# Rotary attention: the order in which blocks of weighted keys are multiplied with the values

### What does this kernel compute?

```python
def attention_fwd(x, wq, wk, wv, wo, n_heads=32):      # T = 1024, C = 512, hd = 16
    xq, xk, xv = project(x)                            # x @ w.T, reshaped to heads
    xq, xk = rotary_pos_emb(xq), rotary_pos_emb(xk)
    scores = jnp.einsum('bqhd,bkhd->bhqk', xq, xk) * scale
    scores = jnp.where(causal[None, None], scores, NEG_INF)
    probs = softmax(scores, axis=-1)
    out = jnp.einsum('bhqk,bkhd->bqhd', probs, xv).reshape(B, T, C)
    return out @ wo.T
...
x = x + attention_fwd(layernorm(x), wq, wk, wv, wo)
```

### What was edited?

Before, block n of a set is multiplied n steps after the set is due. After, all blocks of the set are multiplied in the step in which it is due, one behind the other. The sets "edge" have three blocks (512, 384 and 128 query columns), "full" two (512 each) and "rest" one (256 columns). The matmuls, their operands and their order within a set stay.

```diff
                 for gg in range(NGA):
                     for k in range(SETS):
-                        n = tau - (S * gg + A_SET_END[k] + 2)
-                        if 0 <= n < len(blocks_a(k)):
-                            mix(gg, k, n)
+                        if tau == S * gg + A_SET_END[k] + 2:
+                            for n in range(len(blocks_a(k))):
+                                mix(gg, k, n)
```

### What does the profiler show before the change?

How to read it: one execution, slowest core, us unless ns; L and a number is a source line. 1 busy time by engine, 2 the same in 40 slices (tenths; PEclk the granted TensorE clock), 3 DMA queues, 4 the chain that set the end, 5 groups by cost and what they waited for, 6 DMA issues and landing times. The chain is left out here.

```text
span 1666.8 us, 25633 instructions
## 1 busy us (share of the span) xinstructions
PE 1535.4 (92%) x9096; PEld 1186.6 (71%) x9096; DVE 1132.0 (68%) x2845; ACT 827.7 (50%) x2104; POOL 392.8 (24%) x356
## 2 busy tenths in 40 slices
PE   2895999999798799999999999999999999999969
PEld 2772444444487688888888888888888888888757
DVE  6546777774376577677677677677767767767745
ACT  2451455656433455555555555556455555555521
POOL 4100100001253231322323133133133133131130
PEclk9996899999999899999999999999999999999979
DMA  3143533321110100100100010010010010000011
GB/s 144 36 117 90 72 43 40 40 39 53 38 33 1 38 24 4 39 10 17 33 7 26 1 39 26 1 39 26 1 38 26 1 39 17 10 1 1 1 45 52
DMA packets 42656, 54.56 MB, mean 33 GB/s; under 512 B 6304, under 2 KB 24992, under 8 KB 42528
## 3 DMA queue, kind: packets, MB, share of 16 engines
q1 hardware_dynamic: 41568, 52.52, 12.7%
q10 hardware_dynamic: 960, 0.39, 0.1%
HBM read 44.31 MB, written 8.39 MB: 32 GB/s over the span
## 5 line engine op out<-in xcount | busy, mean ns | idle before, releaser
L1653 ACT ACTIVATE prob<-prob,ab_neg_max 128x128 f32<-128x128 f32 (+7 forms) x256 | 201.5, 787 | 252.5 <-DVE ab_neg_max L1760 251.5
L1777 DVE TENSOR_TENSOR ab_pt_l<-ps,ab_pt_h 128x512 fp32r<-128x512 f32 x288 | 197.8, 687 | 73.8 <-ACT ab_pt_h L1681 72.9
L1681 ACT CAST ab_pt_h<-ps 128x512 fp32r<-128x512 f32 x288 | 171.5, 597 | 111.9 <-PE ps L1566 111.2
L1760 DVE CUSTOM_DVE_ANT_0 prob<-ps,rel 128x512 f32<-128x512 f32 (+3 forms) x256 | 150.3, 587 | 107.1 <-PE ps L52 106.4
L989 DVE TENSOR_REDUCE ra_part_max<-ps 128x1 f32<-128x128 f32 (+1 forms) x336 | 164.8, 550 | 50.3 <-PE ps L889 32.6
L50 PE MATMUL ps<-ab_w_h,ab_xt_h 128*128 128x512 f32 (+1 forms) x512 | 186.5, 364 | 6.8 <-DVE ab_v_l L1797 6.3
L1566 PE MATMUL ps<-ident,prob 128*128 128x128 f32 x1152 | 173.5, 273 | 5.8 <-DVE ab_qt_l L1769 4.5
L52 PE MATMUL ps<-ab_w_h,ab_xt_l 128*128 128x512 f32 (+1 forms) x512 | 174.1, 340 | 0.0
L51 PE MATMUL ps<-ab_w_l,ab_xt_h 128*128 128x512 f32 (+1 forms) x512 | 173.6, 339 | 0.0
L1785 DVE TENSOR_SCALAR prob<-prob,ab_recip 128x128 f32<-128x128 f32 (+7 forms) x256 | 166.5, 650 | 9.1
L1566 PEld LDWEIGHTS ps<-ident,prob 128*128 128x128 f32 x1152 | 138.1, 140 | 27.4 <-DVE ab_qt_l L1769 5.8
(11 more groups left out here) (252 smaller groups left out, 3499.7 us busy)
## 6 DMA issues: line engine op xcount, KB each, us to landing
f_raw<-in_wqkv SPq DMA_DIRECT2D x32, 384.0 KB, 3.7
f_raw<-in_wbo SPq DMA_DIRECT2D x32, 256.0 KB, 2.6
ra_first_rows<-in_wa SPq DMA_DIRECT2D x4, 768.0 KB, 9.7
parts<-pa_stage SPq DMA_DIRECT2D x12, 256.0 KB, 3.4
parts<-f_raw SPq DMA_DIRECT2D x12, 256.0 KB, 3.2
ra_q_st<-parts SPq DMA_DIRECT2D x24, 128.0 KB, 6.0
ra_k_st<-parts SPq DMA_DIRECT2D x24, 128.0 KB, 6.3
ra_first_rows<-parts SPq DMA_DIRECT2D x24, 128.0 KB, 6.2
```

What stands on the lines that cost most here:

```text
L1653: act.activation(prob[:, t % 2, h, 0:w], prob[:, t % 2, h, 0:w], ACT.Exp, bias=neg_max[:, t % 2, h, pieces_per_head(t % NT) - 1:pieces_per ...
L1681: act.copy(pt_h[:, n % PT, :], ring_bank("p", u, j)).then_inc(pt_high, 1)
L1760: dve.tensor_tensor_reduce(out=prob[:, t % 2, h, k0:k1], in0=ps[:, n % 2, a:b], in1=const["rel"][:, SLIDE - i * P + k0:SLIDE - i * P + k1] ...
L1777: dve.tensor_tensor(pt_l[:, n % PT, :], ring_bank("p", u, j), pt_h[:, n % PT, :].bitcast(F32), ALU.subtract).then_inc(emptied, 1)
```

### How long did it take before?

| | us |
|---|---|
| median of three runs | 1669.45 |
| lowest and highest | 1667.99, 1669.5 |
| profiled execution | 1668.87 |
| its span | 1666.8 |
| TensorE busy in the span | 1535.4 (92%) |
| VectorE busy | 1132.0 (68%) |
| ScalarE busy | 827.7 (50%) |

### What did the forecast say?

TensorE and VectorE were taken to set the pace in turns; losses of 0.3 and 0.4 made 0.7 us a group, about 5 us over seven groups, the last group evening out: 1674 us, between 1666 and 1680.

### What happened to the run time?

Run time went up by 0.56%.

| | us |
|---|---|
| median before (six runs) | 1667.78 (1666.15 to 1669.5) |
| median after (six runs) | 1677.07 (1676.41 to 1679.15) |
| ratio after to before | 1.0056, 95% interval 1.0043 to 1.0069 |
| span of the profiled execution, before and after | 1666.8 and 1674.8 |

What follows compares the result with a forecast made beforehand.

Steps and rivals of the forecast that it cites:

- the two kinds of wait: In groups with pieces: VectorE idle during merged runs, 0.3 us a group, and step 14's scores waiting for ScalarE, 0.4 us.
- Step 14's wait for the exponential: Mix moved ahead of step 12's scores delays the exponential 0.85 us, to near 296.9; step 14's scores lose 0.4 us.
- VectorE's starvation: At three merged places a group, VectorE's gaps become 1.94 us against 1.82: 0.1 us lost each, 0.3 a group.
- The saved start of a run: Each run costs about 0.2 us beyond its columns; four fewer a group save up to 0.8 us, 6 over 8 groups.
- The sum for a group with pieces: VectorE's and step 14's losses together: 0.7 us a group, about 5 us for the seven groups with pieces.
- The last group: Group without pieces, paced by TensorE and ScalarE in turn: adds a few tenths of a us, which its tail gives back.
- The way to the other side: VectorE's waits overlap the burst better, TensorE alone sets the pace, most saved starts come through: 1665 us; chance of faster 0.17.

### Why the forecast held in direction and was too small

The forecast was slower, at even odds, by some 4.5 us (1674 against 1669.45, the median of three); the kernel became 9.3 us slower. The direction and the two kinds of wait were right, the size was half.

The words first: a mix is TensorE's multiplication of one block of weighted keys with the values, a run is mixes one behind the other, pieces are the scores of the next group, of which VectorE takes the maxima out of three PSUM banks, and the period is the time from one group of heads, 20 steps, to the next.

The main cause: mixes are the work with which TensorE fills the steps in which another engine is the slower one, and the change takes them out of such steps. In two places of a group the other engine then sets the pace. With only the first full set in one run, in step 11, the period went from 34.00 to 34.54 us and the kernel took 1671.16 us against 1667.55; TensorE's waits for exponentials of the tile `pt` grew from 0.5 to 3.7 us between 186 and 400 us. With only the first edge set in one run, in step 5, the period was 34.52 us and the kernel took 1672.22 us, of which some 1.5 us in the trace are a fall of the granted clock that the kernel after does not have; TensorE's waits for VectorE's banks grew from 9.3 to 11.1 us. The remaining two long runs together gave 34.09 us. The whole change has 35.13 us, with 3.7 and 11.4 us of these waits.

Step 14's wait for the exponential, forecast at 0.4 us a group from the two timelines: the mechanism was right, the size 0.53 us. The run in front of the scores of step 12 delays ScalarE's exponential by 0.86 us, as the forecast had it (0.85). The forecast's own times (296.9 less 296.45) leave 0.45 us, which it wrote as 0.4, and the scores begin 0.06 us behind the end of the exponential. After the change these scores wait 0.62 us for ScalarE. Shown by moving the same long run behind the scores of step 12: the wait is gone and the period is 33.77 us, below that of before.

VectorE's starvation, its idle time while TensorE works through a long run, was forecast at 0.1 us for each of three places, 0.3 in all: this is the step that was mis-sized most; it measured 0.59 us, and very unevenly. One place had been read, the one behind the second full set in step 15 with two neighbouring gaps of 1.09 and 0.73 us, and the price was carried to the two edge sets. The forecast of the place itself was exact in the gap, which grew to 1.94 us while the next one vanished, but not in the time: it came out 0.09 us faster, because the eleven maxima behind the gap now take 5.12 us in one stretch where three had taken 1.49 and eight 3.86. The place of the second edge set, from step 19 on, lost 0.17. The place of the first edge set, steps 5 to 7, lost 0.51: its gaps before were 0.97, 0.28 and 0.61 us, after the change 1.83 and 0.64. The last gap did not shrink although the mix behind it became shorter, because TensorE now reaches that step later: in the step between, emptied of its mix, TensorE waits for VectorE's banks (0.31 us at the last piece). That this is VectorE's pace was shown by kernels that leave out half of each piece's columns in the maxima: with them the same long run made the period 0.22 us shorter (31.44 to 31.21 us) instead of 0.52 us longer.

The saved start of a run was put at up to 0.2 us. Two runs of 512 columns took 1.00 and 0.99 us from start to next start, the two in one run take 1.86: 0.13 us, some 0.5 us for four runs a group instead of 0.8. The sum for a group with pieces was 0.7 us and measured 1.13.

The last group, which makes no pieces, was put at a few tenths that its tail gives back. From the first half of the seventh group to the end of the rotary attention 42.70 us became 43.72: 1.0 us more, and nothing came back. In this stretch TensorE's waits for VectorE's banks stayed at 0.4 us; those for exponentials of the tile `pt` grew from 3.3 to 3.9 us and those for ScalarE's copies of finished rows from 1.0 to 2.1, 1.7 us in sum, while the stretch grew by 1.0. So ScalarE is the engine that TensorE waits for there. The runs with one part alone bear this out: the stretch grew by 0.39 us with the first full set in one run, by 0.39 with the second full and the second edge set, and by 1.76 with the first edge set. Without the 1.48 us that the fall of the clock cost in its trace between two exponentials (3.81 us against 2.33), 0.28 are left of the last, and 1.06 in sum. Why the copies wait longer was not tested.

The way to the other side, VectorE's waits overlapping with the long run so that TensorE alone sets the pace, is what the maxima of half the width made true, and only there did the long run of the first edge set shorten the period; the two kernels themselves took 1647.03 us in the order of before and 1647.69 us with this run, one execution each, so that no gain in the total is shown.

The Trainium skill, Perfetto Trace Analysis, section "Optimization Strategy", says that a kernel whose most-contended engine changes over time may gain by interleaving those stretches. This change is the reverse of it on the scale of a microsecond, and the trace agrees: 34.00 us a group interleaved, 35.13 bunched. The same page, section "Matmul Optimizations", asks for matmuls back to back in batches, since the engine scales its power by its use. Here the granted clock was 1.00 (2.4 GHz) from 186 to 434 us of the spans before and after, so longer batches had no clock to win.

### What carries over to other kernels?

Work that nothing waits for yet, as these mixes are until their set is due to be finished, is filler: before it is bunched, look step by step at which engine would be the slower one without it, and count the steps that are emptied as well as those that are filled. The place of a long run mattered more than its length: one step later, behind the scores that start the exponential instead of in front of them, the same 16 matmuls were 0.77 us a group cheaper, and runs of 16 and 24 in two other steps cost 0.09 us together. A price read at one place of a periodic schedule should be read again at each of the others, since here that of a starved VectorE ran from -0.09 to 0.51 us.

### What did the runs show of the hardware?

VectorE's reductions out of PSUM cost less in one stretch than in two: eleven of them 5.12 us, where the same eleven took 1.49 and 3.86 us with a gap between. In the single records a maximum over 512 columns lasts 0.68 us and the next one starts 0.60 us after it, so that some 0.08 us of each lies under its successor; where a stretch is interrupted this is lost. At the two other places the merged stretch saved 0.10 and 0.09 us. Of the 0.23 us here some 0.12 are another thing, a short wait inside the eight, whose third starts 0.72 us behind the second.

Within the groups that have pieces, at a granted clock of 1.00, the executions are alike to a degree that lets parts be added: the growths of three parts measured apart make 1.15 us, and together they made 1.13. The clock can spoil such a sum: in one execution, that with the first edge set in one run, it fell to 0.50 (1.2 GHz) in the last group, where 8 matmuls of 512 columns took 1.86 us from start to next start instead of 1.00.
